# Down products of a gated feed-forward layer by Strassen's seven products, with fp32 sums accumulated in DRAM

### What does this kernel compute?

```python
# layer 0 attention part (linear recurrence), then:
x = layernorm(x + attn(x))                    # 4 x 2048 x 2048, fp32
gate_up = einsum('bsh,oh->bso', x, w_gate_up) # w_gate_up 16384 x 2048
gate, up = split(gate_up, 2, axis=-1)
h = silu(gate) * up                           # 8192 wide
out = einsum('bsi,hi->bsh', h, w_down)        # w_down 2048 x 8192
return layernorm(x + out)
```

### What does the change do?

The down products of the first seven waves are cut into 56 tiles (wave, half of the columns, one of four pairs of token chunks). Each tile is one Strassen step on 2x2 blocks (two token chunks of 128, two column blocks of 512, two halves of the wave's 1024 rows): seven products m1 to m7 of four matmuls each. They run between the products of a pair eight pairs later, two down products after every two products of the pair. VectorE forms sums of h once for each wave, sums of down weights once for each half of the columns, and the recombination of each tile: six sums in fp32, with two copies by ScalarE. A tile's four 128x512 blocks are added to a DRAM scratch `acc_d` by two accumulating transfers of 512 KB, issued on GpSimd's queue among the weight loads; `acc` is stored there first. The SBUF room of `acc` goes to down weights and staging. The pair's temporaries are single instead of double, and its weight sums are split and moved. The last wave stays plain; it reads the rows of `acc_d` back.

Cut to its core (removed lines of rewritten functions are left out, too):

```diff
+EARLY = 8
+ORDER = (0, 4, 1, 5, 2, 6, 3, 7)
...
+    acc_d = nc.dram_tensor("acc_d", [TOK, D], F32).ap()
...
+    st12 = at("st12", [128, 1024], F32, RC + 54 * KB)
+    tmp = at("tmp", [128, 3 * NT], F32, RC + 58 * KB)
...
+    st34 = at("st34", [128, 2 * 1024], F32, RD + 56 * KB)
...
+        for c in range(NCH):
+            sy.wait_ge(s_accn, c + 1)
+            sy.dma_start(acc_d[c * 128:(c + 1) * 128, :], acc[:, c * D:(c + 1) * D]).then_inc(d_acc, 16)
...
+            sy.dma_start(row[p][:, :], acc_d[c * 128:(c + 1) * 128, :]).then_inc(d_xr[p], 16)
...
+        def accumulate(d):
+            cp, np_ = tile_of(d)
+            cols = slice(np_ * 1024, np_ * 1024 + 1024)
+            g.wait_ge(s_x12, d + 1)
+            g.wait_ge(s_x11, d + 1)
+            g.dma_start(acc_d[cp * 128:(cp + 1) * 128, cols], st12[:, :], accum_op=ALU.add).then_inc(d_s12, 16)
+            g.wait_ge(s_x21, d + 1)
+            g.wait_ge(s_x22, d + 1)
+            o = (d % 2) * 1024
+            g.dma_start(acc_d[(cp + 4) * 128:(cp + 5) * 128, cols], st34[:, o:o + 1024],
+                        accum_op=ALU.add).then_inc(d_s34[d % 2], 16)
...
+        for j in range(1, NPAIR + 1):
+            if j + 2 < NPAIR:
+                pair(j + 2)
+            elif j < NPAIR:
+                last_load(j - (NPAIR - 2))
+            if j == EARLY // 2:
+                g.wait_ge(d_acc, 16 * NCH)
+            if j > EARLY:
+                accumulate(j - EARLY - 1)
+            if 4 <= j and j % 4 < 3 and j // 4 - 1 < 2 * NW - 1:
+                down_load(j // 4 - 1, j % 4)
...
+        def half_product(bank, left, stride, right, fresh=True):
...
+            for kk in range(4):
+                mm = t.matmul(P[bank][:, :], left[0][:, left[1] + kk * stride:left[1] + kk * stride + 128],
+                              right[:, kk * 512:(kk + 1) * 512], start=(fresh and kk == 0), stop=(kk == 3),
+                              skip_group_check=not fresh)
+            mm.then_inc(s_dp, 1)
...
+        def down_product(d, name):
+            w, g14, cp = d // 8, d // 4, d % 4
+            new = hnew[w % 2]
+            h = (w % 2) * WP * TOK + cp * 128
+            if name == "m2":
+                t.wait_ge(d_wd[g14 % 2][0], 16 * (g14 // 2 + 1))
+                t.wait_ge(s_hs, 16 * (w + 1))
+                if d:
+                    t.wait_ge(s_dk, 2 * d)
+                else:
+                    t.wait_ge(s_k, 2 * (EARLY - NPL))
+                half_product(1, (new, 512 + cp * 128), 1024, wblock(g14, 1))
+            elif name == "m4":
+                t.wait_ge(s_tw, 5 * g14 + 1)
+                if d:
+                    t.wait_ge(s_x45, d)
+                    t.wait_ge(s_x21, d)
+                else:
+                    t.wait_ge(s_fh, 4)
+                half_product(3, (hraw, h + 4 * TOK + NT), TOK, wnew(0))
+            elif name == "m5":
+                t.wait_ge(d_wd[g14 % 2][1], 16 * (g14 // 2 + 1))
+                t.wait_ge(s_dk, 2 * d + 1)
+                half_product(1, (new, cp * 128), 1024, wblock(g14, 2))
+            elif name == "m1":
+                t.wait_ge(s_tw, 5 * g14 + 2)
+                if d:
+                    t.wait_ge(s_x11, d)
+                else:
+                    t.wait_ge(s_wev, 30)
+                half_product(5, (new, 4 * 1024 + cp * 128), 512, wnew(1))
+            elif name == "m3":
+                t.wait_ge(s_tw, 5 * g14 + 3)
+                if d:
+                    t.wait_ge(s_x22, d)
+                else:
+                    t.wait_ge(s_wev, 32)
+                half_product(7, (hraw, h), TOK, wnew(2))
+            elif name == "m7":
+                t.wait_ge(s_tw, 5 * g14 + 4)
+                t.wait_ge(s_xd12, d + 1)
+                half_product(5, (hraw, h + 4 * TOK), TOK, wblock(g14, 0), fresh=False)
+            elif name == "m6":
+                t.wait_ge(s_tw, 5 * g14 + 5)
+                t.wait_ge(s_x12, d + 1)
+                half_product(7, (hraw, h + NT), TOK, wblock(g14, 3), fresh=False)
...
+        for j in range(EARLY, NPAIR):
+            d = j - EARLY
+            gu_product(j, "M2")
+            gu_product(j, "M4")
+            if d:
+                down_product(d - 1, "m1")
+                down_product(d - 1, "m3")
+            gu_product(j, "M5")
+            gu_product(j, "M1")
+            if d:
+                down_product(d - 1, "m7")
+                down_product(d - 1, "m6")
+            gu_product(j, "M3")
+            gu_product(j, "M7")
+            down_product(d, "m2")
+            down_product(d, "m4")
+            gu_product(j, "M6")
+            down_product(d, "m5")
+        for name in ("m1", "m3", "m7", "m6"):
+            down_product(NQ - 1, name)
...
+        def period_act(j):
+            q, d = j - NPL, j - EARLY
+            sc.wait_ge(s_prod, place(j, "M2"))
             if q:
+                sc.wait_ge(s_c22, q)
+            sc.activation(temp(0), P[0][:, :], AF.Copy).then_inc(s_k, 1)
+            sc.wait_ge(s_prod, place(j, "M5"))
+            if q:
+                sc.wait_ge(s_fh, 2 * NPL + 2 * q)
+            sc.activation(temp(1), P[1 if j < EARLY else 0][:, :], AF.Copy).then_inc(s_k, 1)
+            if d >= 0:
+                sc.wait_ge(s_dp, dplace(d, "m2"))
+                if d >= 2:
+                    sc.wait_ge(d_s34[d % 2], 16 * (d // 2))
+                sc.activation(part34(d, 1), P[1][:, :], AF.Copy).then_inc(s_dk, 1)
             sc.wait_ge(s_c12, q + 1)
+            sc.activation(temp(1), temp(1), AF.Silu).then_inc(s_fsil, 1)
             sc.wait_ge(s_c11, q + 1)
+            sc.activation(temp(2), P[4][:, :], AF.Silu).then_inc(s_fsil, 1)
+            if d >= 0:
+                sc.wait_ge(s_dp, dplace(d, "m5"))
+                if d:
+                    sc.wait_ge(d_s12, 16 * d)
+                sc.activation(part12(1), P[1][:, :], AF.Copy).then_inc(s_dk, 1)
...
+        def h_sums(j):
+
+            w, kk = j // WP, j % WP - 4
+            m = 4 * w + kk
+            new = hnew[w % 2]
+            v.wait_ge(s_fh, 2 * j + 2)
+            if m == 0:
+                v.wait_ge(d_acc, 16 * NCH)
+            if w >= 2 and kk == 0:
+                v.wait_ge(s_dp, dplace(8 * (w - 1) - 1, "m6"))
+            o = (w % 2) * WP * TOK + kk * TOK
+            v.tensor_add(new[:, kk * 1024:(kk + 1) * 1024], hraw[:, o:o + TOK],
+                         hraw[:, o + 4 * TOK:o + 5 * TOK]).then_inc(s_hs, 1)
+            v.tensor_add(new[:, 4096 + kk * 512:4096 + (kk + 1) * 512], hcol(w, kk, 0),
+                         hcol(w, kk + 4, 1)).then_inc(s_hs, 1)
+            v.wait_ge(s_hs, 4 * m + 1)
+            v.tensor_sub(hcol(w, kk + 4, 0), hcol(w, kk + 4, 0), hcol(w, kk + 4, 1)).then_inc(s_hs, 1)
+            v.tensor_sub(hcol(w, kk, 1), hcol(w, kk, 1), hcol(w, kk, 0)).then_inc(s_hs, 1)
...
+                v.tensor_sub(wnew(0), b21, b11).then_inc(s_tw, 1)
...
+        def down_d12(d):
+            v.wait_ge(s_dp, dplace(d, "m1"))
+            v.wait_ge(s_x21, d + 1)
+            v.tensor_sub(part34(d, 1), P[5][:, :], part34(d, 1)).then_inc(s_xd12, 1)
...
+        def down_d45(d):
+            v.wait_ge(s_dp, dplace(d, "m4"))
+            v.wait_ge(s_dk, 2 * d + 2)
+            v.tensor_sub(part12(0), P[3][:, :], part12(1)).then_inc(s_x45, 1)
...
+        def period_sums(j):
+
+            q, d = j - NPL, j - EARLY
+            prev = d - 1
+            if (j - 1) % WP >= 4 and (j - 1) // WP < NW - 1:
+                h_sums(j - 1)
+            if d >= 0 and d % 4 == 1:
+                down_weight(d // 4, "T7")
+            if j < EARLY and j > NPL:
+                sum_in_place(j)
+            if prev >= 0:
+                down_d12(prev)
+            if d >= 0 and d % 4 == 0:
+                down_weight(d // 4, "T4")
+            if prev >= 0:
+                down_c12(prev)
+            if d >= 0 and d % 4 == 1:
+                down_weight(d // 4, "T6")
             v.wait_ge(s_k, 2 * q + 2)
+            v.wait_ge(s_prod, place(j, "M4"))
+            if q:
+                v.wait_ge(s_fh, 2 * NPL + 2 * q - 1)
+            v.tensor_sub(temp(2), P[2][:, :], temp(1)).then_inc(s_d45, 1)
+            v.tensor_add(P[2][:, :], P[2][:, :], temp(0)).then_inc(s_c21, 1)
+            if prev >= 0:
+                down_c11(prev)
+            if j >= EARLY:
+                sum_in_place(j)
+            v.wait_ge(s_prod, place(j, "M1"))
             v.wait_ge(s_c21, q + 1)
+            v.tensor_sub(temp(0), P[4][:, :], temp(0)).then_inc(s_d12, 1)
+            if prev >= 0:
+                down_c22(prev)
+            if d >= 0 and d % 4 == 0:
+                down_weight(d // 4, "T1")
+            if j + 1 < NPAIR:
+                sum_diagonal(j + 1)
+            v.wait_ge(s_prod, place(j, "M3"))
             v.wait_ge(s_d45, q + 1)
+            v.tensor_add(temp(1), P[6][:, :], temp(1)).then_inc(s_c12, 1)
+            if j + 1 < NPAIR:
+                sum_new(j + 1)
+            v.wait_ge(s_prod, place(j, "M7"))
```

(245 more changed lines are left out.)

180 lines of the change are left out of this document (80 added, 100 removed).

### What did one profiled run look like?

The page is one execution under the profiler, slowest core; times in us unless marked ns, Lnnn a source line. Parts: engine busy times, 40 slices in busy tenths (PEclk is TensorE's granted clock), DMA queues, the critical chain, the costliest instruction groups (busy, mean ns, idle before and its releaser), DMA issues.

```text
span 1685.5 us, 21954 instructions; the slowest of 8 cores (1683.4 to 1685.5 us)
## 1 busy us (share of the span) xinstructions
PE 1670.1 (99%) x7846; PEld 758.6 (45%) x7846; DVE 975.6 (58%) x1364; ACT 284.7 (17%) x464; POOL 116.2 (7%) x227
## 2 busy tenths in 40 slices
PE   8999999999999999999999999999999999999998
PEld 3444444444444444444444444444444444444443
DVE  4317884835566456646754664575366556636655
ACT  2011123412112001101200210121021001101235
POOL 4111111000010000000000000000000000000000
PEclk9999999999999999999999999999999999999999
DMA  9999667374284444444454454454444445445434
GB/s 164 167 169 158 113 113 139 89 172 89 38 147 78 77 84 91 84 78 89 79 95 78 76 100 75 76 93 83 76 87 89 76 81 94 79 79 93 76 81 157
DMA packets 54457, 166.90 MB, mean 99 GB/s; under 512 B 21584, under 2 KB 21840, under 8 KB 45136
## 3 DMA queue, kind: packets, MB, share of 16 engines
q0 software_dynamic: 31392, 141.83, 48.6%
q1 hardware_dynamic: 21424, 19.71, 4.2%
q10 hardware_dynamic: 1536, 3.95, 0.6%
HBM read 294.67 MB, written 8.40 MB: 180 GB/s over the span
## 4 chain that ended last, share of the span: by engine, by line
PE 98%; DMA 2%; DVE 0%; issue 0%; ACT 0%; SPq 0%; DVEq 0%; ACTq 0%; POOLq 0%
PE p L596 44%; PE p L653 26%; PE p L471 15%; PE p L540 7%; PE p L431 5%; DMA gu<-wgu 1%; PE p L589 1%; PE p L580 1%; DMA x_f<-x_t 1%; PE p L512 0%; DVE gu L1017 0%; DVE nsum L1014 0%; ACT acc L837 0%; DVE xT L851 0%; DVE xsq L1096 0%
## 5 line engine op out<-in xcount | busy, mean ns | idle before, releaser
L653 PE MATMUL p<-wd_s,hbuf 128*128 128x512 bf16 x1952 | 423.8, 379 | 0.0
L653 PEld LDWEIGHTS p<-wd_s,hbuf 128*128 128x128 bf16 x1952 | 191.0, 98 | 230.3
L1004 DVE TENSOR_TENSOR acc<-acc,p 128x512 f32<-128x512 f32 x224 | 154.1, 688 | 225.4 <-PE p L653 225.4
L471 PE MATMUL p<-xT,ring 128*128 128x512 bf16 x1152 | 252.0, 379 | 0.0
L596 PE MATMUL p<-act,gu 128*128 128x512 bf16 x992 | 234.3, 379 | 0.0
L596 PE MATMUL p<-act,nsum 128*128 128x512 bf16 x992 | 224.2, 379 | 1.4 <-DVE gu L1017 1.4
L596 PE MATMUL p<-t,gu 128*128 128x512 bf16 x992 | 224.2, 379 | 0.0
L471 PEld LDWEIGHTS p<-xT,ring 128*128 128x128 bf16 x1152 | 112.6, 98 | 132.0
L596 PEld LDWEIGHTS p<-act,nsum 128*128 128x128 bf16 x992 | 97.0, 98 | 118.7 <-issue 1.9
L596 PEld LDWEIGHTS p<-t,gu 128*128 128x128 bf16 x992 | 97.1, 98 | 117.0
L596 PEld LDWEIGHTS p<-act,gu 128*128 128x128 bf16 x992 | 97.1, 98 | 117.0 <-issue 0.2
(11 more groups left out here) (118 smaller groups left out, 1103.8 us busy)
## 6 DMA issues: line engine op xcount, KB each, us to landing
gu<-wgu POOLq DMA_DIRECT2D x64, 1024.0 KB, 9.1
wd_s<-wd POOLq DMA_DIRECT2D x61, 512.0 KB, 7.8
ring<-wpan POOLq DMA_DIRECT2D x36, 512.0 KB, 8.4
wo_s<-wo POOLq DMA_DIRECT2D x16, 512.0 KB, 10.3
acc<-x_loc SPq DMA_DIRECT2D x8, 1024.0 KB, 12.3
xcar<-x_car POOLq DMA_DIRECT2D x8, 512.0 KB, 29.8
out_loc<-acc ACTq DMA_DIRECT2D x8, 416.0 KB, 3.6
xT<-x_t POOLq DMA_DIRECT2D x6, 512.0 KB, 31.3
```

Source lines behind the costliest of these rows:

```text
L471: return t.matmul(P[bank_of(g)][:, :], ring[:, s * D + k * 128:s * D + (k + 1) * 128], xT[:, k * TOK + n2 * NT:k * TOK + (n2 + 1) * NT], s ...
L653: mm = t.matmul(P[bank][:, 0:cw], hbuf[:, kk * TOK + ci * 128:kk * TOK + (ci + 1) * 128], down_rhs(w, n, kk, c0, cw), start=(kk == 0), sto ...
L1004: v.tensor_add(sl, sl, P[5 + q % 3][:, :]).then_inc(s_dacc, 1)
```

### How long did it take before?

| what | value |
|---|---|
| time, median of 3 runs | 1687.5 us (1687.19 to 1687.62) |
| profiled execution, its own time | 1687.08 us |
| its span on the slowest core | 1685.5 us |
| TensorE busy (matmul) | 1670.1 us, 99% |
| VectorE busy | 975.6 us, 58% |
| ScalarE busy | 284.7 us, 17% |
| GpSimd busy | 116.2 us, 7% |
| chain that ended last | TensorE 98%, transfers 2% |
| line 653 (down products), matmul busy | 423.8 us |
| line 1004 (adding a group to `acc`), busy | 154.1 us in 224 sums |
| transfers | 166.90 MB, mean 99 GB/s |

### What did the forecast say?

The prediction took TensorE to set the time where the change acts: 1687.5 us, less 48.4 for matmuls taken away, plus 6 for stalls, longer end fills and row loads, gave 1645 us, range 1637 to 1676.

### Faster or slower?

Run time went up by 10.2%.

The change made the kernel slower: 1860.1 us, median of 4 runs (1857.9 to 1862.15), against 1687.56 us before (4 runs), ratio 1.1022 (95% interval 1.1003 to 1.1041). The forecast was 1645 us.

The account below looks back on a forecast made before the run.

Parts of the forecast that it names:

- the price of an accumulating transfer: Transfer queue, changed stage: each 512 KB add costs as a cast of that size, 2.9 us; queue 81% full.
- its strongest other side: Adds cost twice a cast, transfers take 20.6 us a period against 18.1, TensorE waits; about 1780 us; slower 0.19.
- The matmuls taken away: TensorE, down products: 1568 matmuls instead of 1792, so 224 of 0.216 us go, 48.4 us less.
- VectorE keeping up: VectorE, changed stage: sums take about 13.5 of 18.1 us a period, 16.3 in the heaviest, ending before products need them.
- 6 us for stalls: Allowance in the whole kernel for stalls, longer fills at the end and row loads: 6 us added.

Follow-up runs that it names:

- fewer casts: Changed kernel with plain copies for eight transposes before the stage; from the third down-weight load on, each takes 16 of 128 rows, adds whole: 1739.3 us.

### Why was the prediction wrong?

**The main cause.** The step that failed was the price of an accumulating transfer. The forecast took it as that of a cast of the same size, 2.9 us for 512 KB, because no row of the kernel before had one. In the changed stage, with all eight cores adding, it takes 6.6 us of a core's 16 transfer engines. A period is the work of one pair and one tile; with 8.8 us of weight casts its transfers need 22.1 us, and it measured 22.05, where its 84 matmuls need 18.14. The transfer engines were busy all the time (1.01 of the stage). That the adding is what costs is shown by one edit: in two kernels that also replace eight transposing transfers ahead of the stage by plain copies, adding took 1872.5 us and storing the same bytes 1663.6, so the adding costs 209 us there. With stores the new order gains 24 us on the kernel before; with adds, as it was made, the change loses 173.

The 6.6 us is no price of adding as such. The core that began first, each counted from its own start, moved its first two adds at 171 GB/s, 3.1 us each, which is near the forecast's price and would have fitted: 8.8 + 6.2 = 15.0 us a period. The casts behind them then moved 108 GB/s, against 178 in the kernel before, and a core that began among the last moved its first adds at 79 GB/s. What the forecast lacked is thus likely what eight cores do to each other when all of them add; no run had one core add alone.

**The path of the loss** was the one that the forecast named as its strongest other side: ScalarE's copy of the down product m5 waits until the accumulating transfer from the same buffer has landed (378.6 us in 53 waits), then VectorE's sum of m4 and m5 and ScalarE's next copy are late, then TensorE, which waited 93.6 us for that copy and 27.6 for a weight sum behind VectorE's sum. The forecast gave this side 1780 us, from an add at twice a cast's price; 2.3 times and 22.05 us a period gave 1860. Its mechanism was right, its weight in the chances (0.19 for slower) too small: with 8.8 us of casts in 18.1, adds at 1.6 times a cast already fill the queue, and with no row that prices an add such a price was open.

**The matmuls taken away** were as forecast: 224 of 0.216 us, 48.4 us. Where the transfers fit, eight matmuls still start 1.73 us apart. The three such kernels (storing all rows, or adding 16 of the 128 rows, or 128 of the 1024 columns) have a period of 18.45 us.

**VectorE keeping up** was nearly right. It was busy 687 of 900 us in these kernels, 14.1 us a period of summed durations; the forecast had 13.5. But the forecast had each sum end 0.2 to 1 us before the product that needs it, and one did not: M7, the pair's product that goes on adding to the bank from which VectorE forms the sum d12, waits for that sum in each period, and its weight load can start only then. That makes (18.45 - 18.14) x 55 = 17 us, and once TensorE waits 4.2 us before the down products begin. The forecast allowed 6 us for stalls; the new order's own cost, by the kernels whose transfers fit, is 1664 - 1639 = 25 us (1639 is 1687.5 less 48.4), of which 21 are these.

**What stays open.** With 96 of 128 rows added the kernel took 1734.6 us, 55 more than the sum of casts and adds gives, so that sum holds at the full size and for fewer casts (1739.3 us, where it had 1749), but not for a smaller add. The prices in it are averages of the stage: they differ by core and moment. Why adding costs this much was not taken apart. The Trainium skill ("Collectives: The Full Stack", section "The bandwidth ceiling: the fold count and why AG ≠ RS ≠ AR") says of ReduceScatter, a reduction by transfers, that it is slower than a copy because its add reads two sources, with about half a copy's rate, not because the adding costs cycles. As an estimate by that page, twice a store's 2.3 us among the casts would be 4.6 us, a period of 18.0 us of transfers and a time near 1664 us. The changed stage does not agree: 6.6 us, 2.9 times the store, and the measurement decides. On the core that began first an add took 3.1 us, 2.4 times the 1.3 of a first store on an empty queue, which is closer.

### What carries over to other kernels?

Work that is moved from VectorE and SBUF into transfers is paid from the transfer engines' budget; add up what a period holds, at a measured price for each kind of transfer, before comparing it with TensorE. An operation that no trace prices deserves a measurement first, with every core at work and the other transfers running: here the first two adds of the first core took 3.1 us each, as forecast, and the stage paid 6.6. A forecast with the price open should have gone by the largest price that the budget stands, (18.1 - 8.8) / 2 = 4.65 us, and asked how sure it is that an add is cheaper than that: 18.1 us is what a period's matmuls need, 8.8 what its casts take.

### What did the hardware show unexpectedly?

- The first adds of 128 rows of 4 KB from SBUF to DRAM moved 171 GB/s on the core that began first and 79 on one that began among the last, with the engines full on both; casts of weights moved 108 to 180 GB/s, and plain stores of the same rows 262 GB/s over 2 us in which the engines were only 0.65 busy.
- The cost of adding goes mostly by bytes; an eighth of the bytes, together with the casts, takes 0.61 of the engines' time as 16 whole rows, 0.68 as 128 short ones.
- After TensorE's long waits its granted clock falls to half, 1.2 of 2.4 GHz. Stretches of the changed kernel around a wait of 5.22 us (from 1036.8 to 1042.0; the third column from the end is the clock as a share of 2.4 GHz):

```profile
1036.00:1038.00 2.00, 0.81 (x4) 0.20 (x2) 0.00 (x0) 0.00 (x0) 0.00 (x0) 1.00 1.06 82
1038.00:1040.00 2.00, 0.00 (x0) 0.00 (x0) 0.00 (x0) 0.00 (x0) 0.00 (x0) 1.00 0.90 84
1040.00:1042.00 2.00, 0.00 (x0) 0.01 (x1) 0.50 (x1) 1.09 (x2) 0.00 (x0) 0.59 1.07 121
1042.00:1044.00 2.00, 1.97 (x5) 0.72 (x6) 2.00 (x6) 0.00 (x0) 0.00 (x0) 0.50 1.09 104
```

  Eight matmuls then take 3.57 us against 1.89 elsewhere. This is why TensorE's busy time is 1702 us here and 1628 us with plain stores, for the same matmuls. With 96 of the 128 rows added the transfer engines were as full (1.02 from 700 to 1300 us), TensorE waited at most 2.2 us for that copy, and the clock was 1.00; so the fall goes with the long waits and not with full transfers. Whether it also lengthened the time was not separated.
